# The rare branch moved out of line, and a Mamba-like block's per-pair work reordered on TensorE and VectorE

## What was changed

The body of `carried()` on SyncE, ScalarE, VectorE and TensorE is placed behind each engine's other code; the flag's test branches there, and it branches back. On TensorE the product of `x_tok` with `dec` comes right behind the products into `dstate_psum`, ahead of the next X projection, instead of behind the C projection; the product of the state then ends y. VectorE's part of a step is reordered: one quarter of the late modulation and the two operations on y come ahead of the arguments of the next `dec`, and `wb_sum`, `out_low` and the halo copies come last. ScalarE makes `y_hi` before it takes the exponential of the next `dec`. The sign of a gate is made by bit operations, in one instruction instead of two; the steps on `gate_b` come at four hidden groups instead of three.

```diff
@@ -300,6 +300,24 @@
 
         block = ctx.enter_context(nc.Block())
 
+        head_of = {}
+
+        def leave_for_carried(eng, name):
+
+            flag = eng.value_load(carry_flag[0:1, 0:1].bitcast(I32))
+            head_of[name] = nc.cur_bb
+            eng.br_cond(flag != 0, f"{name}_carried", f"{name}_pairs")
+            nc.switch_bb(f"{name}_pairs")
+
+        def place_carried(eng, name, carried):
+
+            pairs = nc.cur_bb
+            eng.br(f"{name}_done")
+            nc.switch_bb(f"{name}_carried", parent=head_of[name])
+            carried()
+            eng.br(f"{name}_pairs")
+            nc.switch_bb(f"{name}_done", parent=pairs)
+
 
         @block.sync
...
@@ -396,8 +414,7 @@
 
             step(None, 0)
             sp.wait_ge(flag_ready, 1)
-            with sp.If(sp.value_load(carry_flag[0:1, 0:1].bitcast(I32)) != 0):
-                carried()
+            leave_for_carried(sp, "sp")
             for u in range(PAIRS - 1):
                 step(u, u + 1)
             step(PAIRS - 1, None)
...
@@ -620,14 +637,18 @@
                     nc.scalar.activation(e_cum[i][:], cum_h[i][:], ACT.Exp).then_inc(ecum_ready, 1)
                     if cur is None:
                         gate_tanh(nxt)
-                    act.wait_ge(decay_arg, nxt + 1)
-                    nc.scalar.activation(dec[i][:], dec[i][:], ACT.Exp).then_inc(decay_ready, 1)
                 if cur is not None:
                     i = cur % 2
                     act.wait_ge(y_ready, cur + 1)
                     since(act, out_psum, cur - 1)
                     since(act, ylo_ready, cur - 1)
                     nc.scalar.copy(y_hi[i][:], y_raw[i][:]).then_inc(yhi_ready, 1)
+                if nxt is not None:
+                    i = nxt % 2
+                    act.wait_ge(decay_arg, nxt + 1)
+                    nc.scalar.activation(dec[i][:], dec[i][:], ACT.Exp).then_inc(decay_ready, 1)
+                if cur is not None:
+                    i = cur % 2
                     since(act, ystats_done, 2 * (cur - 1))
                     nc.scalar.activation(y_sq[i][:], y_raw[i][:], ACT.Square).then_inc(ysq_ready, 1)
                 if cur is not None and nxt is not None:
...
@@ -776,18 +796,16 @@
                 nc.vector.tensor_scalar(h_raw[:, k, tokens], ps[bank][:, 0:tokens.stop], mod_col[:, vec + 1, k:k + 1],
                                         mod_col[:, vec, k:k + 1], ALU.mult, ALU.add).then_inc(hraw_ready, 1)
 
-            def gate_part(part, row, bank, gates):
-
+            def gate_part(part, row, source, gates):
 
                 sign = t_row[:, 0, :]
                 before = GATE_STEPS * gates
                 if part == 0:
-                    nc.vector.tensor_copy(row[:], bank[:]).then_inc(gate_read, 1)
+                    nc.vector.tensor_scalar(row[:], source[:], 0.0, None, ALU.add).then_inc(gate_step, 1)
                 elif part == 1:
-                    dve.wait_ge(gate_read, gates + 1)
-                    nc.vector.tensor_scalar(sign, row[:], 0.0, 2.0, ALU.is_ge, ALU.mult).then_inc(gate_step, 1)
                     dve.wait_ge(gate_step, before + 1)
-                    nc.vector.tensor_scalar(sign, sign, -1.0, None, ALU.add).then_inc(gate_step, 1)
+                    nc.vector.tensor_scalar(sign.bitcast(I32), row[:].bitcast(I32), SIGN, ONE, ALU.bitwise_and,
+                                            ALU.bitwise_or).then_inc(gate_step, 1)
                 elif part == 2:
                     dve.wait_ge(gate_step, before + 2)
                     nc.vector.tensor_tensor(row[:], sign, row[:], ALU.mult).then_inc(gate_step, 1)
...
@@ -921,28 +939,9 @@
                     for n, (row, bank, done) in enumerate(((wb_sum, ps[1], s2_ready), (wg_sum, ps[0], s1_ready))):
                         dve.wait_ge(wsums_psum, n + 1)
                         nc.vector.tensor_tensor(row[:], bank[:], gate_a[:], ALU.mult).then_inc(done, 1)
-                if nxt is not None:
-                    i = n % 2
-                    nc.vector.scalar_tensor_tensor(wb_sum[:], o_raw[i][:], bt, wb_sum[:], ALU.mult, ALU.add)\
-                        .then_inc(wsums_step, 1)
-                    if cur is None:
-                        halo_by_token(n)
-                        out_low(n)
-                        earlier()
-
-                    dve.wait_ge(cum_loaded[i], 4 * loads(n))
-                    since(dve, y_psum, n - 1)
-                    for a in range(2):
-                        for c in range(OC):
-                            part = slice(c * P, (c + 1) * P)
-                            ins = nc.vector.scalar_tensor_tensor(dec[i][:, a, part], cum_b[i][:, a, part],
-                                                                 ncum[:, c, 2 * n + a:2 * n + a + 1], causal[:],
-                                                                 ALU.add, ALU.min)
-                    ins.then_inc(decay_arg, 1)
-                    if cur is not None:
-                        out_low(n)
+                if cur is not None and nxt is not None:
+                    late_mod(GA + cur // KT, cur % KT)
                 if cur is not None:
-                    i = u % 2
                     dve.wait_ge(y_psum, u + 1)
                     dve.wait_ge(xT_ready, u + 1)
                     since(dve, ylo_ready, u - 1)
@@ -954,24 +953,47 @@
                     dve.wait_ge(gate_ready, u + 1)
                     nc.vector.scalar_tensor_tensor(y_raw[i][:], y_raw[i][:], 0.5, gate[i][:], ALU.mult, ALU.mult)\
                         .then_inc(y_ready, 1)
+                if nxt is not None:
+                    i = n % 2
+                    if cur is None:
+                        nc.vector.scalar_tensor_tensor(wb_sum[:], o_raw[i][:], bt, wb_sum[:], ALU.mult, ALU.add)\
+                            .then_inc(wsums_step, 1)
+                        halo_by_token(n)
+                        out_low(n)
+                        earlier()
+
+                    dve.wait_ge(cum_loaded[i], 4 * loads(n))
+                    since(dve, y_psum, n - 1)
+                    for a in range(2):
+                        for c in range(OC):
+                            part = slice(c * P, (c + 1) * P)
+                            ins = nc.vector.scalar_tensor_tensor(dec[i][:, a, part], cum_b[i][:, a, part],
+                                                                 ncum[:, c, 2 * n + a:2 * n + a + 1], causal[:],
+                                                                 ALU.add, ALU.min)
+                    ins.then_inc(decay_arg, 1)
+                if cur is not None:
+                    i = u % 2
                     dve.wait_ge(y_ready, u + 1)
                     dve.wait_ge(yhi_ready, u + 1)
                     since(dve, out_psum, u - 1)
                     nc.vector.tensor_tensor(y_lo[i][:], y_raw[i][:], y_hi[i][:].bitcast(F32), ALU.subtract)\
                         .then_inc(ylo_ready, 1)
                 if nxt is not None:
+                    i = n % 2
                     if cur is not None:
+                        nc.vector.scalar_tensor_tensor(wb_sum[:], o_raw[i][:], bt, wb_sum[:], ALU.mult, ALU.add)\
+                            .then_inc(wsums_step, 1)
+                        out_low(n)
                         halo_by_token(n)
 
-                    i = n % 2
                     dve.wait_ge(tanh_ready, n + 1)
                     nc.vector.scalar_tensor_tensor(gate[i][:], gate[i][:], 1.0, ps[1][:, 0:OWN], ALU.add, ALU.mult)\
                         .then_inc(gate_ready, 1)
-                if cur is not None and 0 <= cur - GA_AT < KT:
+                if cur is not None and 0 <= cur - GA_AT < GATE_STEPS:
                     if cur == GA_AT:
                         dve.wait_ge(mod_psum, GA + 1)
                     gate_part(cur - GA_AT, gate_a, ps[5], 0)
-                if cur is not None:
+                if cur is not None and nxt is None:
                     late_mod(GA + cur // KT, cur % KT)
 
...
@@ -1081,8 +1102,10 @@
                     block_free(dve, m, piece)
                     nc.vector.tensor_copy(w_hi[m % 2][:, part], w_raw[m % 2][:, part]).then_inc(w2hi_ready, 1)
                     split_low(m, piece)
-                if 0 < g < KT:
-                    gate_part(g, gate_b, None, 1)
+                if 0 < g <= KT:
+                    if g == 1:
+                        dve.wait_ge(gate_read, 1)
+                    gate_part(g - 1, gate_b, gate_b, 1)
                 if g == KT:
                     dve.wait_ge(gate_step, 2 * GATE_STEPS)
                     dve.wait_ge(b2_loaded, 16)
...
@@ -1247,6 +1270,12 @@
                             ins = nc.tensor.matmul(ps[3][head, P * (c + 1) + HD * a:P * (c + 1) + HD * (a + 1)],
                                                    lhsT=b[:, head], rhs=x_by[:, head], start=True, stop=True)
                     ins.then_inc(dstate_psum, 1)
+                    pe.wait_ge(mixed_ready, 2 * (u + 1))
```

(55 more changed lines are left out.)

## What the kernel has to compute

```python
mod = (silu(c) @ wmod).reshape(1, 6, 1, -1)
sa, ca, ga, sb, cb, gb = (mod[:, j] for j in range(6))
ga = (2 * (ga >= 0) - 1) * maximum(abs(ga), 0.25)      # gb alike
h = layernorm(x) * (1 + ca) + sa
x_t, z_t, b_t, c_t, a_log = split(h @ W_in.T)          # 32 heads of 64
decay = exp(-exp(a_log))

def step(states, inp):                                 # scan over 2,048 tokens
    xt, bt, ct, dec = inp
    states = states * dec[:, :, None, None] + xt[..., None] * bt[:, :, None, :]
    return states, einsum('bhpn,bhn->bhp', states, ct) + xt * D

y = y * silu(z_t)
y = (y - mean(y)) * rsqrt(var(y) + EPS) * gamma + beta
x = x + ga * (y @ W_out.T)
h = layernorm(x) * (1 + cb) + sb
x = x + gb * (gelu(h @ proj1.T + b1) @ proj2.T + b2)   # 2,048 hidden
```

## Baseline

| | |
|---|---|
| median of 3 runs | 302.0 us |
| the profiled execution's own time | 301.74 us |
| its span, slowest core | 299.9 us |
| spans of the eight cores | 293.4 to 299.9 us |
| TensorE busy | 276.2 us, 92% |
| VectorE busy | 239.6 us, 80% |
| ScalarE busy | 142.2 us, 47% |
| GpSimd busy | 163.6 us, 55% |

### One profiled run, no edit

How to read it: one execution, slowest core, us unless ns; L and a number is a source line. 1 busy time by engine, 2 the same in 40 slices (tenths; PEclk the granted TensorE clock), 3 DMA queues, 4 the chain that set the end, 5 groups by cost and what they waited for, 6 DMA issues and landing times. The chain is left out here.

```text
span 299.9 us, 6332 instructions; the slowest of 8 cores (293.4 to 299.9 us)
## 1 busy us (share of the span) xinstructions
PE 276.2 (92%) x2020; PEld 243.3 (81%) x2020; DVE 239.6 (80%) x469; ACT 142.2 (47%) x312; POOL 163.6 (55%) x154
## 2 busy tenths in 40 slices
PE   7697908999999999999999999999998999989994
PEld 7665807898998888888889889889876899768992
DVE  6649607898898898898988988989988876999834
ACT  3744404555454544544555546446454165453421
POOL 6318403647647657586576485675668404583500
PEclk9959687999999999999999999999998579999999
DMA  7980289785454894844676538596414020536201
GB/s 155 278 296 22 29 225 307 182 245 135 176 156 100 207 285 82 179 124 156 156 221 220 154 92 193 153 129 175 133 70 144 0 70 2 155 128 196 83 2 70
DMA packets 17619, 44.13 MB, mean 147 GB/s; under 512 B 2320, under 2 KB 8880, under 8 KB 15152
## 3 DMA queue, kind: packets, MB, share of 16 engines
q1 hardware_dynamic: 17584, 43.69, 54.3%
HBM read 43.11 MB, written 0.57 MB: 146 GB/s over the span
## 5 line engine op out<-in xcount | busy, mean ns | idle before, releaser
L434 POOL TENSOR_TENSOR w_lo<-w_raw,w_hi 128x512 fp32r<-128x512 f32 x83 | 116.2, 1403 | 66.9 <-ACT w_hi L509 52.1
L1106 PE MATMUL bank<-hT_hi,w_hi 128*128 128x256 f32 x312 | 93.7, 300 | 0.0
L1107 PE MATMUL bank<-hT_lo,w_hi 128*128 128x256 f32 x312 | 89.2, 286 | 0.0
L1108 PE MATMUL bank<-hT_hi,w_lo 128*128 128x256 f32 x312 | 89.2, 286 | 0.0
L1106 PEld LDWEIGHTS bank<-hT_hi,w_hi 128*128 128x128 f32 x312 | 60.6, 194 | 3.6 <-issue 0.2
L1107 PEld LDWEIGHTS bank<-hT_lo,w_hi 128*128 128x128 f32 x312 | 60.7, 195 | 0.6
L1108 PEld LDWEIGHTS bank<-hT_hi,w_lo 128*128 128x128 f32 x312 | 60.6, 194 | 0.0
L509 ACT CAST w_hi<-w_raw 128x512 fp32r<-128x512 f32 x84 | 51.4, 618 | 4.3 <-DMA w_raw<-w_blocks_dram 4.3
L457 POOL TENSOR_TENSOR c_dec<-cT,e_cum 128x256 f32<-128x256 f32 x16 | 10.2, 638 | 43.2 <-ACT cT L614 35.8
L938 DVE SCALAR_TENSOR_TENSOR dec<-cum_b,ncum,causal 128x128 f32<-128x128 f32 x64 | 18.0, 340 | 7.8 <-issue 7.8
L960 DVE TENSOR_TENSOR y_lo<-y_raw,y_hi 128x256 fp32r<-128x256 f32 x16 | 14.5, 905 | 8.5 <-ACT y_hi L630 8.5
(11 more groups left out here) (183 smaller groups left out, 577.3 us busy)
## 6 DMA issues: line engine op xcount, KB each, us to landing
w_raw<-w_blocks_dram SPq DMA_DIRECT2D x15, 1024.0 KB, 6.5
w_raw<-w_blocks_dram SPq DMA_DIRECT2D x16, 512.0 KB, 3.9
o_raw<-w_out_dram SPq DMA_DIRECT2D x16, 256.0 KB, 5.4
cum_b<-cum_rows_scratch SPq DMA_DIRECT2D x32, 128.0 KB, 7.5
w_mod_sb<-w_mod_dram SPq DMA_DIRECT2D x4, 1024.0 KB, 8.8
cum_h<-cum_rows_scratch SPq DMA_DIRECT2D x32, 64.2 KB, 8.0
w_mod_sb<-w_mod_dram SPq DMA_DIRECT2D x8, 256.0 KB, 7.5
w_raw<-w_blocks_dram SPq DMA_DIRECT2D x4, 256.0 KB, 12.0
```

What stands on the lines that cost most here:

```text
L434: nc.gpsimd.tensor_tensor(w_lo[m % 2][:, part], w_raw[m % 2][:, part], w_hi[m % 2][:, part].bitcast(F32), ALU.subtract).then_inc(wlo_pool, 1)
L1106: nc.tensor.matmul(bank, lhsT=hi_l, rhs=hi_r, start=start, stop=False)
L1107: nc.tensor.matmul(bank, lhsT=hi_l, rhs=lo_r, start=False, stop=False)
L1108: return nc.tensor.matmul(bank, lhsT=lo_l, rhs=hi_r, start=False, stop=stop)
```

## Expected

The prediction took TensorE to bound the sixteen pairs of heads. From 302.0 us it took 6.4 us for the branch and 2.0 us in the pairs, and added 0.5 us: about 294.1 us, likeliest 294.0, range 289.5 to 298.5 us.

## Timing with the edit

Slower: a run takes 3.6% more time than it did.

The kernel after took 312.0 us (median of 4 runs) against 301.6 us of the kernel before; the ratio is 1.036, with a 95% interval of 1.033 to 1.039. So it is slower, by 10.4 us in the medians. One of the four runs of each kernel fell into a slower state of the chip (323.6 and 328.9 us, in the latter with a granted clock of 0.78 to 0.81 on four cores); it counts in the medians and not in the ratio. The profiled execution took 312.16 us, and its slowest core's span is 310.4 us, 10.5 us more than before.

A forecast was written before the change was run, and what follows sets the result against it.

The forecast's parts named there:

- but with slack: VectorE's new order: the halo copies have later steps than before, yet still have time to spare; no cost counted.
- The branch: Jump over the general path before the first pair: usual case falls through, TensorE's 7.9 us hole closes, net gain 6.4 us.
- a wait of 2 us: After the closed hole: TensorE waits for the product behind the late decay rows, 2 us off the gain.
- 0.5 us for the clock: After the hole TensorE had run at half speed; closing the hole gains back 0.5 us.
- 0.5 us at the end: Kernel's end: each engine must jump over the general path, partly hidden behind the output store; adds 0.5 us.
- TensorE's order: In the pairs: state wait of 0.24 us and one matmul form change fall away where they occur; 0.13 us in each of 15, 2.0 us.
- The 0.17 us of idle time: TensorE in the pairs: idle time behind one change of matmul form, saved by grouping the narrow matmuls; 0.17 us where it occurs.
- The way to a slower kernel: Whole kernel: the outcome that the change makes it slower, given a chance of 0.07.
- The gate's sign: The change to the sign of the gate: claimed to be off the path, with no time counted.

## Review

### Why the prediction was wrong

**The main cause: the halo copies came too late on VectorE.** The prediction said that VectorE's new order puts the halo copies later, "but with slack". That step failed. In the kernel before, TensorE's product that ended y started at 136.61 us; from there VectorE had only the two operations on y and `y_lo` ahead of the halo copies. Rows of that step's timeline, first VectorE's, then TensorE's first transpose of the next step:

```profile
137.32 0.48 DVE L951 SCALAR_TENSOR_TENSOR y_raw<-xT,col,bank 128x256 f32<-128x256 f32 x1 [0.22 <-PE bank L1277]
...
139.82 0.28 DVE L877 COPY x_halo<-bank 128x128 f32<-128x128 f32 x1
140.02 0.28 DVE L878 TENSOR_TENSOR b_halo<-bank,w_end 128x128 f32<-128x128 f32 x1
```

```profile
141.56 0.38 PE L1224 MATMUL bank<-ident,xT 128*128 128x128 f32 x2
```

The copies ended at 140.30 us, 1.3 us ahead of their use. In the kernel after, the state product that ends y started at 126.15 us, and between it and the copies stand also the next `dec`, `wb_sum` and `o_lo`:

```profile
126.15 0.61 PE L1296 MATMUL bank<-c_dec,state 128*128 128x128 f32 x4
...
126.79 0.48 DVE L950 SCALAR_TENSOR_TENSOR y_raw<-xT,col,bank 128x256 f32<-128x256 f32 x1
127.31 0.42 DVE L954 SCALAR_TENSOR_TENSOR y_raw<-y_raw,gate 128x256 f32<-128x256 f32 x1
127.65 1.13 DVE L970 SCALAR_TENSOR_TENSOR dec<-cum_b,ncum,causal 128x128 f32<-128x128 f32 x4
129.30 0.68 DVE L979 TENSOR_TENSOR y_lo<-y_raw,y_hi 128x256 fp32r<-128x256 f32 x1 [0.51 <-issue]
129.90 1.77 DVE L984 SCALAR_TENSOR_TENSOR wb_sum<-o_raw,col,wb_sum 128x512 f32<-128x512 f32 x1
131.59 1.22 DVE L887 SCALAR_TENSOR_TENSOR o_lo<-o_raw,col,o_hi 128x512 fp32r<-128x512 f32 x1
132.74 0.28 DVE L895 COPY x_halo<-bank 128x128 f32<-128x128 f32 x1
132.94 0.28 DVE L896 TENSOR_TENSOR b_halo<-bank,w_end 128x128 f32<-128x128 f32 x1
```

```profile
131.83 0.63 PE L1333 MATMUL bank<-o_hi,y_lo 128*128 128x512 f32 x2
133.47 0.41 PE L1247 MATMUL bank<-ident,xT 128*128 128x128 f32 x2 [1.01 <-DVE b_halo L896]
```

From the start of the state product it is 133.22 - 126.15 = 7.1 us to the end of the copies, while TensorE's own work behind that product ends at 132.46 us, after 6.3 us. In the kernel before these two are 3.7 us and 4.95 us (136.61 to 141.56): the change gave VectorE 1.4 us more time and put 3.4 us more ahead of the end of the copies. So TensorE stood for 1.01 us in this step, and 12.9 us in 13 of the 14 steady steps. With the two copies moved ahead of `wb_sum` and `o_lo`, and nothing else changed, these waits were gone and the kernel took 303.1 us instead of 312.0 (four runs, 300.5 to 305.9 us). In the other direction, `wb_sum` and `o_lo` put ahead of the copies in the kernel before made it 322.9 us (one run) instead of 301.7, with steady steps of 12.91 us instead of 11.60.

The size of VectorE's load is not the cause: with the late modulation moved behind the copies VectorE stood idle in the middle of the steps, waiting for TensorE's state product (18.6 us in 15 steps), and the steady step was 12.39 us all the same. It is the length of a chain from TensorE through VectorE back to TensorE. A part of that length is that `wb_sum` and `o_lo` also ran slower in their new places, 1.77 and 1.22 us in the step shown instead of 0.87 and 0.74 us; how much of the wait would stay without this was not measured. ScalarE's new order was never run alone.

**The branch: the hole closed, the gain did not last.** I expected 7.9 us less a wait of 2 us, plus 0.5 us for the clock, less 0.5 us at the end. That the usual case falls through without a hole was right: TensorE's first step started at 39.15 us instead of 46.35, and a wait of TensorE of 6.8 to 10.1 us that ends in nothing the profile shows stands at this place in the four kernels of this study whose branch jumps over the general path there, and in none of the four where it falls through. So the trace ties this wait to its place and to the branch taken there; what TensorE does in it no row shows. But the term was mis-sized: it priced only the wait of the first pair for its decay rows. With the branch alone moved the kernel took 299.7 us, ratio 0.999 (0.995 to 1.002). TensorE's first step began 8.4 us sooner and its second only 2.9 us, since 2.4 us went to a wait behind the first pair's decay rows and 3.4 us to one behind the second pair's. At the end, from VectorE's last operation to the end of the span, it was 3.9 to 4.5 us in each of the four kernels with the moved branch, and 2.3 us in each of the four others: about 2 us, where I had added 0.5. That this is the jump over the general path is argued from its place, not shown by a row. The low clock, counted at 0.5 us, was gone with the branch alone moved: the granted clock was 1.00 from 38 to 62 us, also around TensorE's waits of 2.4 and 3.4 us, against 0.50 from 44 to 48 us in the kernel before. It was still there in the kernel after, 0.50 from 44 to 50 us, where the wait of 3.48 us for `x_tok` ends at 45.17 us. What the clock alone is worth was not measured.

In the kernel after even the 2.9 us were gone, and its second step started only 0.2 us sooner than before. Its first step started 1.2 us later than with the branch alone moved, and took 19.81 us. The late modulation, now early, had to wait for its weights there and stood ahead of y in VectorE's order; with it moved back behind the copies, the first step took 18.42 us.

```profile
52.08 0.49 DVE L768 TENSOR_SCALAR e_hT<-w_mod_sb,cc 128x512 f32<-128x512 f32 x1 [4.67 <-DMA w_mod_sb<-w_mod_dram]
```

**TensorE's order: right in direction, too small in each step.** I counted 0.13 us a step, 2.0 us in all. With it alone most steps took 11.2 to 11.3 us instead of 11.60, and the kernel 299.4 us instead of 301.7, ratio 0.991 (0.989 to 0.994). That this total is near 2.0 us is luck: the larger gain of the steps was in part taken back by one step of 14.59 us. The 0.17 us of idle time that I counted did not fall away: over 60 to 222 us TensorE's weight loads of that line (L1106) stand without a cause 14 times, 2.4 us in all, in the kernel before and with the new order alike. What made the steps shorter was not separated. In the kernel after this gain is there too, under the wait: 12.39 - 1.0 is 11.4 us, less than 11.60.

**The way to a slower kernel.** The prediction gave it 0.07. The danger lay in VectorE's new order, which I dismissed in one sentence.

**The gate's sign.** The prediction had it off the path. In the kernel after TensorE waited for an operation on the gate once, 0.3 us; no run changed the sign alone.

### What to carry to other kernels

When an engine's order within a loop is changed, list for each of its results who needs it next and when, and follow the chain until it comes back to the engine where it began. Two engines can both be idle in one step, and then the length of that chain sets the step (waits of 20.9 us on VectorE and 16.5 us on TensorE in steps of 12.91 us, with `wb_sum` and `o_lo` ahead of the copies in the kernel before). A result that costs 0.28 us and opens the other engine's next step goes ahead of everything that has a whole step of time. A hole that is closed early in a kernel is worth only as much as the loads behind it come sooner (2.9 of 8.4 us with the branch alone moved): look up when they land before the hole's length is put in the sum.

### What the runs showed of the hardware

The same VectorE operation takes very different times by where it falls. `wb_sum`, 128x512, took 0.75 to 1.77 us in the kernel before with a mean of 1.10 us, and after the reordering a mean of 1.66 us:

```profile
L984 DVE SCALAR_TENSOR_TENSOR wb_sum<-o_raw,col,wb_sum 128x512 f32<-128x512 f32 x15 | 25.0, 1664 | 0.0
```

At 129.90 us, where it took 1.77 us, GpSimd was working on `w_lo`, 1.47 us from 129.65, and then on `y_sum`, 1.18 us from 131.08. `o_lo` went from a median of 0.74 us to 1.22 us. In the kernel before no instruction of GpSimd lies beside any of its 16 times (0.73 to 0.75 us); in the kernel after 13 of the 16 took 1.22 or 1.23 us, each with `y_sum` and then `yy_sum` of GpSimd beside it. It is not so every time: the `o_lo` at 57.33 us took 0.74 us, though `yy_sum` started at 57.45. No run here took GpSimd's work away. These longer operations are part of the 7.1 us of the chain above: at the times of the step shown of before, 0.87 and 0.74 us, `wb_sum` and `o_lo` would have been 1.4 us shorter together, more than the wait of 1.01 us. So the copies' late place might have cost little had the two operations ahead of them not met GpSimd; this is argued, not shown.
